# Combine: the maxima products of two tiles on the two halves of TensorE's rows

### What does this kernel compute?

```python
logits = (jnp.einsum('tzd,ed->tze', x, phi_w) + phi_b).reshape(t, z, n, p)
D = jax.nn.softmax(logits, axis=3)      # over the slots
C = jax.nn.softmax(logits, axis=2)      # over the experts, for each slot
...
Y = jnp.einsum('tznp,npH->tzH', C, Y_tilde)
```

### What was edited?

In dispatch the two bf16 parts are written twice, so that rows 0 to 63 and rows 64 to 127 of `g.nmt` hold the same; the memset of the zero columns goes. In combine the selection matrix has ones in all 128 rows. TensorE computes the logits of two tiles, then the maxima products of both, the even tile's from rows 0 to 63 and the odd tile's from rows 64 to 127; the `p_y` products keep their places otherwise. TensorE's ten turns are written out in place of a loop of three passes over two turns with two turns before and two behind.

```diff
@@ dispatch, gpsimd
-                pool.memset(nm[:, :, :], 0.0).then_inc(setup, 1)
...
-                        pool.tensor_copy(nm[:, r, 0:PS], nmc[:, r, :]).then_inc(nm_step, 1)
+                        parts = nm[:, r, :].rearrange("p (a x s) -> p a x s", a=2, s=PS)
+                        twice = bc(nmc[:, r, :].unsqueeze(1), [128, 2, PS])
+                        pool.tensor_copy(parts[:, :, 0, :], twice).then_inc(nm_step, 1)
                         pool.wait_ge(nm_step, t)
-                        pool.tensor_tensor(nm[:, r, PS:2 * PS], nmc[:, r, :], nm[:, r, 0:PS], ALU.subtract).then_inc(nm_done, 1)
+                        pool.tensor_tensor(parts[:, :, 1, :], twice, parts[:, :, 0, :], ALU.subtract).then_inc(nm_done, 1)
@@ combine
-                pool.tensor_copy(selp[:, :], g.slotsel).then_inc(setup, 1)
+                pool.tensor_copy(selp[:, :], g.slotsum).then_inc(setup, 1)
...
                     pe.matmul(p_c[k % NC][:, :], g.phi[:, 128 * k:128 * k + 128], x3.rearrange("p b s -> p (b s)"),
                               start=True, stop=False, skip_group_check=True)
-                    pe.matmul(p_c[k % NC][:, :], selp[:, :], g.nmt[:, bass.ds(TB * t, TB), :].rearrange("p b s -> p (b s)"),
+
+                def maxima(t, k):
+                    half = slice(64 * (k % 2), 64 * (k % 2) + 64)
+                    pe.matmul(p_c[k % NC][:, :], selp[half, :], g.nmt[half, bass.ds(TB * t, TB), :].rearrange("p b s -> p (b s)"),
                               start=False, stop=True, skip_group_check=True).then_inc(c_mm, 1)
...
                     for k in range(ET):
-                        if there(t):
+                        if k % 2 == 0 and there(t):
                             logits(t, k)
+                            logits(t, k + 1)
+                            maxima(t, k)
+                            maxima(t, k + 1)
...
-                turns(pe, turn)
+                for t in range(TURNS + 2):
+                    turn(t, t % 2, t // 2)
```

More of the change, by code:

```diff
@@ L1498, in _ @@
                 pool.memset(zeros[:, :], 0.0).then_inc(setup, 1)
-                pool.memset(nm[:, :, :], 0.0).then_inc(setup, 1)
                 pool.tensor_copy(identb[:, :], g.ident).then_inc(setup, 1)
-                pool.wait_ge(setup, 4)
+                pool.wait_ge(setup, 3)
                 def turn(t, v):
@@ L1526, in _ @@
             def _(pe):
-                pe.wait_ge(setup, 4)
+                pe.wait_ge(setup, 3)
                 for q in range(QC):
@@ L1581, in _ @@
                 act.sem_inc(lg_done, 2)
-                act.wait_ge(setup, 4)
+                act.wait_ge(setup, 3)
                 act.wait_ge(shift_done, 1)
```

### What did one profiled run look like?

One profiled execution on the slowest core, in us unless ns is written; L12 is line 12 of the kernel. 1 busy time (PEld: TensorE's weight loads), 2 busy tenths in 40 slices (PEclk: granted clock), 3 DMA queues, 4 the chain that ended last, 5 costly groups with the idle time before them and its releaser, 6 DMA issues. The chain is left out here.

```text
span 1544.8 us, 28584 instructions
## 1 busy us (share of the span) xinstructions
PE 1182.8 (77%) x9307; PEld 700.7 (45%) x9332; DVE 1010.4 (65%) x1657; ACT 707.2 (46%) x2140; POOL 419.9 (27%) x420
## 2 busy tenths in 40 slices
PE   4995613777701994488888878888888779999998
PEld 2663301255500773255555542333333234666667
DVE  4443476034386387477776764999999835776776
ACT  1334402433341352388888863666666324222230
POOL 1222277373000000000000001889898900000000
PEclk9995556855555996599999996999999968999999
DMA  3001262722100000300000000000000030000000
GB/s 94 0 0 19 36 218 94 247 59 55 40 0 6 1 1 23 93 1 0 0 0 0 0 27 1 0 1 1 0 0 1 0 124 0 8 7 7 7 7 21
DMA packets 64826, 46.30 MB, mean 30 GB/s; under 512 B 38145, under 2 KB 59841, under 8 KB 64193
## 3 DMA queue, kind: packets, MB, share of 16 engines
q1 hardware_dynamic: 59538, 39.86, 8.9%
q10 hardware_dynamic: 5088, 3.61, 0.7%
q0 software_dynamic: 144, 2.10, 0.3%
HBM read 35.07 MB, written 6.29 MB: 27 GB/s over the span
## 5 line engine op out<-in xcount | busy, mean ns | idle before, releaser
L1319 ACT ACTIVATE exp_scores<-p_score,neg_score_max 128x128 f32<-128x128 f32 x512 | 182.7, 387 | 27.8 <-DVE neg_score_max L1382 27.8
L1560 PE MATMUL p_slots_in<-logits,x_slots_in 128*128 128x512 f32 x256 | 133.9, 615 | 30.1 <-ACT x_slots_in L1625 22.5
L1836 ACT ACTIVATE exp_t<-p_comb 128x512 f32<-128x512 f32 x128 | 76.4, 597 | 162.6 <-PE p_comb L1795 128.9
L1804 PEld LDWEIGHTS p_y<-slots_out,exp_t 128*128 128x128 f32 x1024 | 130.8, 192 | 38.3 <-issue 30.9
L1552 PE MATMUL p_logit<-phi_t,x_slots_in_t 128*128 128x512 f32 x256 | 137.4, 627 | 1.3 <-ACT logits L1606 0.8
L1510 POOL TENSOR_TENSOR logits<-logits,slot_max 128x2048 f32<-128x2048 f32 x32 | 116.5, 3641 | 65.5 <-DVE neg_expert_max L1649 41.2
L1793 PE MATMUL p_comb<-x_t,phi_t 128*128 (+1 forms) x256 | 132.5, 600 | 2.0 <-POOL slot_sel L1783 1.8
L1804 PE MATMUL p_y<-slots_out,exp_t 128*128 128x128 f32 x1024 | 131.2, 275 | 1.2
L1649 DVE TENSOR_REDUCE neg_expert_max<-logits 128x32 f32<-128x2048 f32 x32 | 119.2, 3724 | 0.0
L1520 POOL TENSOR_TENSOR logits<-logits,dispatch_sums 128x2048 f32<-128x2048 f32 x32 | 116.5, 3643 | 0.0
L1319 ACT ACTIVATION_READ_ACCUMULATOR exp_scores<-p_score,neg_score_max 128x1 f32 x512 | 115.9, 226 | 0.0
(11 more groups left out here) (254 smaller groups left out, 2371.7 us busy)
## 6 DMA issues: line engine op xcount, KB each, us to landing
toeplitz<-in_fir_taps SPq DMA_DIRECT2D x16, 1024.0 KB, 9.9
kt_qt_b<-qkv SPq DMA_DIRECT2D x32, 128.0 KB, 2.0
expert_w<-in_expert_w SPq DMA_DIRECT2D x1, 4096.0 KB
x_res<-in_x SPq DMA_DIRECT2D x4, 512.0 KB, 11.2
scratch_blocks<-diag_blocks SPq DMA_DIRECT2D x32, 64.0 KB, 1.8
low<-scratch_blocks SPq DMA_DIRECT2D x1, 2048.0 KB
scratch_inv<-inv POOLq DMA_DIRECT2D x1, 2048.0 KB, 7.2
inv_blocks<-scratch_inv SPq DMA_DIRECT2D x128, 16.0 KB, 1.7
```

The lines of the kernel that those rows point to most:

```text
L1319: ins = act.activation(e[:, u, h, :], p_s[k][:, j * S:(j + 1) * S], ACT.Exp, bias=nmx[:, u, h:h + 1], accum_out=sm[:, u, h:h + 1])
L1560: mm = pe.matmul(p_x[q][:, :], xs[:, (v - USE) % 2, :], lg[:, (v - USE) % NL, 512 * q:512 * q + 512], start=False, stop=True, skip_group_c ...
L1804: mm = pe.matmul(p_y[u][:, j * D:(j + 1) * D], ec[:, u, k, j * S:(j + 1) * S], g.yt[:, k, :], start=k == 0 and j == 0, stop=k == ET - 1, s ...
```

### What were the times without the change?

| | us |
|---|---|
| median of 3 runs | 1550.18 |
| profiled execution, its time | 1547.16 |
| its span | 1544.8 |
| combine, first to last matmul | 1280.24 to 1540.85 |
| TensorE busy, 1391 to 1422 us | 30.84 of 31.00, granted clock 1.00 |
| VectorE busy, same stretch | 22.26 |
| ScalarE busy, same stretch | 8.96 |
| TensorE busy in experts, 1262 to 1270 us | 8.00 of 8.00, granted clock 0.50 |
| dispatch, 1120 to 1200 us: VectorE, TensorE, GpSimd busy | 79.65, 70.85, 71.50 |
| mean of one weight load, f32 p_y and bf16 maxima | 192 ns and 99 ns |

### What was expected?

TensorE was taken to bound combine. A pair's maxima products go from 0.44 to 0.42 to 0.43 us, about 1 us gained over 64 pairs, against 0.5 us for paired exponentials: no change, 1550 us, range 1542 to 1558.

### What happened to the run time?

Run time stayed within half a per cent, up by 0.4%.

The kernel became slower: 1554.36 us (median of 9 runs, 1552.21 to 1556.72) against 1548.22 us (9 runs of before, 1546.35 to 1552.22), a ratio of 1.004 with a 95% interval of 1.0028 to 1.0051. That is 6.1 us more. The profiled execution has a span of 1551.9 us against 1544.8 us before. TensorE's work in combine starts at 1280.11 us in it and ends at 1547.88, before it was 1280.24 to 1540.85: the difference lies in combine, and the larger copies of dispatch don't delay it.

A forecast was written before the change was run, and what follows sets the result against it.

The forecast's parts named there:

- TensorE as the limit: In combine TensorE sets the end, busy 30.84 of 31.00 us between 1391 and 1422 us at clock 1.00.
- its larger GpSimd copies: In dispatch VectorE is the limit (79.6 of 80 us), which hides the slightly larger GpSimd copies.
- Two halves overlap: In combine a pair's two 64-row maxima products run side by side, costing 0.22 us instead of 0.44.
- The price of the two changes at 0.20 to 0.21 us: In combine, changing the array from 128 rows to 64 and back costs each pair 0.20 to 0.21 us.
- The second source: Alternating 64-row and 32-column matmuls in experts leave 0.42 us for two changes at half clock, 0.21 at full, an estimate.
- The possibility of 6 us faster because a bf16 load is shorter: In combine a bf16 weight load (99 ns against 192) may make changes 0.1 us cheaper each pair; faster had chance 0.34.
- The rival for slower: In combine the second product doesn't overlap, changes are still paid: 0.65 us a pair, 13 us more, 1563; slower 0.28.
- The exponentials that come two at a time: At the end of combine the last p_combsum waits on the adds of two tiles, not one: 0.5 us in all.
- the written-out program: In combine TensorE's loop shows no gap in the chain, so writing it out should bring nothing.

### Why was the prediction wrong?

The forecast was no change, 1550 us in a range of 1542 to 1558. The kernel took 1554.36 us against 1548.22, slower by 0.4%, which is clear of noise. The time lay in the range; the direction was missed. That it lay in the range says little of the working: the 0.10 us by which a pair of products was priced too low come to only 6 us of 1550.

**The cause.** TensorE sets the end in combine, and on it each pair of tiles now makes a visit to another shape of the array. The visit takes two changes, 128 rows to 64 and back, at 0.30 us together, for a saving of 0.22 us of columns. That is 0.08 to 0.09 us lost per pair (4.02 us against 3.93 to 3.94), times 64 pairs 5 to 6 us, against 6.1 measured. Four measurements carry it. With the maxima products back on all 128 rows and the rest of the change kept, the kernel took 1549.3 us, 1.0008 of before (0.9997 to 1.002). With both products on the same half it took 1568.88 us and a pair 4.24. Without maxima products a pair took 3.50 (one run), which puts the visit with its products at 4.02 - 3.50 = 0.52 us. With one visit for each tile the kernel took 1588.12 us (one run), a tile 2.27 us against 1.97 before.

**TensorE as the limit: right.** In the stretch that was read, 1391 to 1422 us, it was busy for 30.84 of 31.00 us before and 31.00 after, at a granted clock of 1.00 in both. Dispatch did hide its larger GpSimd copies: combine starts at 1280.11 us, before at 1280.24.

**Two halves overlap: right.** I read it from the p_score matmuls of cross attention, which run in two 32-row strips (two f32 matmuls, recorded as four instructions). It holds for 64-row halves: one product in a visit and two side by side both take 0.32 us, and two on one half take 0.54.

**The price of the two changes at 0.20 to 0.21 us: the step that failed.** The forecast put a pair of products at 0.42 to 0.43 us; it is 0.52. The forecast named the two changes and the overlap, and put the changes a third too small. The 0.20 was read from the start of the p_score group to the start of the group behind it, 1.06 us over an ideal of 0.86. But a matmul behind a change is recorded from its weight load on, and the load itself waits some 0.09 us for what went ahead. This wait on entering lies ahead of the p_score record. The group ahead of p_score in the timeline of before shows it:

```profile
764.91 1.04 PE L1243 MATMUL p_expt<-const,exp_scores 128*128 128x128 f32 x8
```

The eight f32 instructions stretch from 764.91 to the start of p_score at 765.88, 0.97 us, where the eight of p_y take 0.89: 0.08 us that belonged to the sum and were left out. The 0.20 is then the first f32 load of 0.11 (as the p_y group shows it, 0.20 less the 0.09) and one wait of 0.09. That division of the p_score rows is a reading of the trace; the 0.30 is what runs showed.

**The second source, 0.42 us for two changes at half clock in experts, halved to 0.21: failed too.** The step that failed is the halving. In the kernel with one visit for each tile, the first tiles of combine ran at a granted clock of 0.50: there a visit cost 0.39 us (two tiles of one trace), near the 0.42 from experts, and at 1.00 it cost 0.29 to 0.30. So the price fell by about a quarter where the clock doubled. Scaled by that, the 0.42 would have given some 0.32, an estimate. The shapes differ as well (in experts one side has weights of 32 columns), and what that does to the price was not separated.

**The possibility of 6 us faster because a bf16 load is shorter: a right term at the wrong border.** The kind of the load does count. With one product of a pair on 64 rows and a bf16 product on 128 rows behind it a pair took 4.15 us; with the two exchanged, so that the f32 p_y load followed, 4.23 to 4.24. But in this change only the load on entering is bf16; on leaving it is the f32 load of p_y. The forecast saw only the first.

**The rival for slower, no overlap and 1563 us: not what happened.** The kernel is slower although the overlap is complete.

**The exponentials that come two at a time, 0.5 us, and the written-out program, nothing: right within what can be told.** With the maxima products back on 128 rows, and both of these kept, the kernel was 0.9 us over before, with an interval that includes none (0.9997 to 1.002). In its chain the last p_combsum took 0.99 us against 0.90 before.

By the Trainium skill, TensorEngine Tiling (Array Packing), section Key Properties, a change of the tiling mode (unlike a change of tile) drains TensorE. The trace agrees in that nothing is loaded ahead: the maxima's weight load, made 0.43 us ahead before, now begins 0.09 us after the last logits column. That page's section Theoretical Speedup has up to 2x for a contract dimension of 64 or less. Here the columns do go twice as fast, 0.22 for 0.43 us, and the visit with its two products is slower as a whole, 0.52.

### What carries over to other kernels?

Half the rows are worth using where a stretch in that shape is long: per visit (a stretch in the other shape, with a change before and behind) the columns saved must exceed the two changes, here 0.30 us, or 0.21 with a bf16 load behind. Two 512-column bf16 products save only 0.22; at a granted clock of 0.50 they would save 0.43 against 0.39, an estimate from the first tiles of combine with one visit each. So don't carry a price from one clock to the other by their ratio. Products of f32, or four tiles to a visit, would have more to save, which was not tried. To price a change of shape from a trace, add up a whole cycle of groups, the one ahead and the one behind included, and compare it with a stretch of one shape; and check that the weight loads behind both changes are of the kind that yours will be.

### What did the runs show of the hardware?

A change between 128 and 64 rows stops the loading of weights ahead: a load that began 0.43 us ahead of its matmul before began with it after. The price of entering with a bf16 load was 0.10 us, of leaving into an f32 load 0.20, of leaving into a bf16 load 0.11 (0.64 for two products of 0.22, less the 0.10). The recorded loads are 93 to 99 ns for bf16 and 192 ns for f32, and their difference of 0.09 to 0.10 is that of the two prices of leaving; but as a bf16 visit is entered for 0.10 with 0.09 of it before the load begins, a recorded 93 ns load seems to hold the columns up by far less than its length, which these runs don't resolve further. Two 64-row products on different halves run side by side in full (0.32 us for one or two, 0.54 for two on one half). The two changes cost 0.39 us a visit at a granted clock of 0.50 and 0.29 to 0.30 at 1.00, where an f32 load follows; the 0.39 rests on the first tiles of one trace.

The Trainium skill, TensorE: Matmul & The Clock Gate, section LDWEIGHTS (loading the stationary operand), has the load take the columns divided by 1.2 in ns, which for 128 columns makes an estimate of 107 ns. Behind a change the f32 load held TensorE up by about that, 0.20 - 0.09 = 0.11 us; for bf16 next to nothing was seen beyond the 0.09.
